# Message products of a graph layer formed inside the edge loop, and scaled per node afterwards

**Profiler page.** One profiled execution on the slowest core, in us unless ns is written; L12 is line 12 of the kernel. 1 busy time (PEld: TensorE's weight loads), 2 busy tenths in 40 slices (PEclk: granted clock), 3 DMA queues, 4 the chain that ended last, 5 costly groups with the idle time before them and its releaser, 6 DMA issues.

```text
span 1044.5 us, 18181 instructions
## 1 busy us (share of the span) xinstructions
PE 876.2 (84%) x5053; PEld 632.1 (61%) x5053; DVE 804.5 (77%) x1708; ACT 587.6 (56%) x1534; POOL 640.9 (61%) x818
## 2 busy tenths in 40 slices
PE   4989999999837877778777777777777989999998
PEld 3776778787624544444444444444446977888886
DVE  6764788888648899898988988988887776986441
ACT  2655999998436666666666666666663223322221
POOL 4605787887677777777777777777770156762000
PEclk9999999999967787887878888787888999999999
DMA  9922344434477888888888888887871662210020
GB/s 287 262 84 91 127 155 147 152 139 153 157 257 245 250 251 253 248 249 254 246 252 251 243 256 246 250 251 246 257 226 59 210 194 84 82 31 1 1 96 28
DMA packets 112092, 189.90 MB, mean 182 GB/s; under 512 B 18187, under 2 KB 80734, under 8 KB 111990
## 3 DMA queue, kind: packets, MB, share of 16 engines
q0 software_dynamic: 38992, 129.87, 39.0%
q1 hardware_dynamic: 69718, 55.57, 17.6%
q10 hardware_dynamic: 3280, 3.28, 0.9%
HBM read 154.21 MB, written 34.44 MB: 181 GB/s over the span
## 4 chain that ended last, share of the span: by engine, by line
PE 42%; POOL 36%; issue 13%; DVE 4%; DMA 3%; ACT 1%; SPq 0%; DVEq 0%; ACTq 0%; POOLq 0%
POOL big L1426 35%; PE ps L2366 8%; PE ps L2353 8%; PE ps L922 5%; PE ps L933 2%; PE ps L910 2%; PE ps L961 2%; PE ps L986 2%; PE ps L2317 2%; DMA agg_scratch<-big 2%; PE ps L856 2%; PE ps L1007 1%; PE ps L836 1%; PE ps L973 1%; PE ps L1008 1%
## 5 line engine op out<-in xcount | busy, mean ns | idle before, releaser
L1426 POOL DMA_INDIRECT big<-kv_scratch,src_i x392 | 371.0, 947 | 119.2 <-issue 119.2
L1622 PE MATMUL ps<-wmix,edge 128*64 128x256 f32 x784 | 138.7, 486 | 41.1 <-DVE wmix L1811 21.5
L1605 PE MATMUL ps<-edge 64*128 64x256 f32 x784 | 151.1, 518 | 16.7 <-DMA edge<-q_scratch 12.6
L1751 DVE TENSOR_TENSOR big<-big,ps 128x1024 f32<-128x1024 f32 x98 | 119.5, 1219 | 48.6 <-DMA big<-kv_scratch,src_i 44.1
L1605 PEld LDWEIGHTS ps<-edge 64*128 64x128 f32 x784 | 89.2, 244 | 57.6 <-issue 43.4
L1622 PEld LDWEIGHTS ps<-wmix,edge 128*64 128x64 f32 x784 | 62.0, 168 | 97.9 <-DVE wmix L1811 47.1
L1758 DVE TENSOR_REDUCE ps<-big 128x32 f32<-128x1024 f32 x98 | 119.5, 1219 | 0.1
L1811 DVE TENSOR_TENSOR wmix<-big,ps 128x1024 f32<-128x1024 f32 x98 | 114.9, 1212 | 1.0 <-PE ps L1622 1.0
L1501 ACT ACTIVATE edge<-edge 128x64 f32<-128x64 f32 x392 | 102.9, 334 | 0.0
L2279 ACT ACTIVATE big<-ps,fb 128x256 f32<-128x256 f32 (+2 forms) x104 | 39.4, 461 | 99.8 <-PE ps L2353 99.8
L2353 PE MATMUL ps<-big 128*128 128x256 f32 (+2 forms) x416 | 88.7, 368 | 2.8 <-ACT big L2266 2.8
(11 more groups left out here) (348 smaller groups left out, 1783.2 us busy)
## 6 DMA issues: line engine op xcount, KB each, us to landing
edge<-q_scratch SPq DMA_DIRECT2D x196, 64.0 KB
big<-kv_scratch,src_i POOLq DMA_INDIRECT x392, 4.0
edge<-key_scratch SPq DMA_DIRECT2D x98, 64.0 KB
agg_scratch<-big SPq DMA_DIRECT2D x16, 252.0 KB
xn_scratch<-big ACTq DMA_DIRECT2D x5, 640.0 KB, 5.5
mix_scratch<-big SPq DMA_DIRECT2D x25, 128.0 KB, 1.7
big<-xn_scratch SPq DMA_DIRECT2D x25, 128.0 KB, 2.6
edge<-in_x SPq DMA_DIRECT2D x24, 128.0 KB, 2.2
```

Of the source, the lines that this page charges most:

```text
L1426: pool.indirect_dma_start(kv_slots[s][:, k, :], None, kv_d[0:N, :], bass.IndirectOffsetOnAxis(ap=src_i[:, e:e + 1], axis=0)).then_inc(got[ ...
L1605: ins = pe.matmul(qr_ps[g % 2][:, (2 * hg + k) * D:(2 * hg + k + 1) * D], ohT[64 * hg:64 * hg + 64, g % 2, k * P:(k + 1) * P], qwin[64 * h ...
L1622: ins = pe.matmul(sums_of(g)[64 * hg:64 * hg + 64, :], oneh[:, s, k, hg * 64:hg * 64 + 64], msg[:, g % MRING, 2 * hg + k, :], start=(k == ...
L1751: dve.tensor_tensor(k_rows, k_rows, qr_ps[g % 2].rearrange("p (k d) -> p k d", d=D), ALU.mult).then_inc(pr, 1)
```

**Timings so far.**

- time, median of 3: 1044.84 us (1044.63 to 1049.03)
- profiled execution: 1046.2 us, span 1044.5 us
- TensorE busy: 876.2 us (84%)
- VectorE busy: 804.5 us (77%)
- GpSimd busy: 640.9 us (61%)
- ScalarE busy: 587.6 us (56%)
- chain that ended last: PE 42%, POOL 36%, issue 13%, DVE 4%, DMA 3%

**Computes.**

```
# 3125 nodes of width 256 (8 heads of 32), 50000 edges of 3 types, 6 node types
xn   = layernorm(x)
K, Q, V = projections of xn by node type
for t in range(3):                       # edge types
    Ke, Ve = K[src] @ Wa[t], V[src] @ Wm[t]          # per head, 32 x 32
    s  = (Ke * Q[dst]).sum(-1) / sqrt(32) * pri[t]   # only edges of type t
    w  = softmax(s over ALL edges of type t)
    msgs += w * Ve
agg  = segment_sum(msgs, dst)
x    = x + layernorm(agg + xn) * g + b + mix(xn)     # mix: linear attention and a two-layer block
y    = layernorm(x)
wgt  = y @ wr + br ; the top half of the nodes is selected
x    = x + y + (selected: wgt * (gelu(y @ w1 + b1) @ w2 + b2))
```

**Patch.** The sums of a group go to a two-slot buffer; as soon as three groups are there, TensorE multiplies them by the three message matrices, each type apart, inside the edge loop, and SyncE stores 3 KB per window row (`products_scratch`). After the loop the factors are turned and spread by node with small products (which batch a node's row came from is found by comparing batch numbers). Heads and tails are scaled by VectorE before the totals, which go to a table of their own. A node's 3 KB row is fetched, multiplied by its 24 factors and its three types added on VectorE; GpSimd adds the totals to the node's input. FFN weights and the rows of the mix block are loaded during the loop.

```diff
-        ustore = big.take(NG, C, 2 * KW)
+        u_buf = big.take(2, C, CG * 2 * KW)
+        p_buf = big.take(2, PW)                  # PW = ETY * D
 ...
+                def store_products(ck):          # sync, in the edge loop
+                    n, at = columns(ck), W_AT + ck * CR
+                    sp.wait_ge(pk, 2 * ck + 2)
+                    sp.dma_start(sum_d[at:at + n, :], p_buf[0:n, ck % 2, :]).then_inc(p_st[ck % 2], 16)
 ...
+                def keep_products(step):         # scalar, in the edge loop
+                    ck, half = step // 2, step % 2
+                    act.wait_ge(pp, step + 1)
+                    if half == 0:
+                        at_least(act, p_st[ck % 2], 16 * (ck // 2))
+                    keep_part(columns(ck), ck % 2, half).then_inc(pk, 1)
 ...
+                def multiply(to, u, n, types):   # tensor
+                    for j, t in enumerate(types):
+                        for ch in range(C):
+                            ins = pe.matmul(to[0:n, (j * C + ch) * P:(j * C + ch + 1) * P],
+                                            u[:, ch, 0:n * ETY].rearrange("p (m t) -> p m t", t=ETY)[:, :, t],
+                                            bd_m[:, t, :], start=True, stop=True)
+                    return ins
+                def products_by_type(step):
+                    ck = step // 2
+                    pe.wait_ge(ue, CG * ck + chunk_groups(ck))
+                    at_least(pe, pk, step)
+                    multiply(ps[0], u_buf[:, ck % 2, :, :], columns(ck), ((0, 1), (2,))[step % 2]).then_inc(pp, 1)
 ...
                 for b in range(-1, NB - 1):
 ...
                     target_rows(2 * b + 1)
                     turn_sums(2 * b - 4)
+                    for step in steps_at(2 * b - 4):
+                        products_by_type(step)
 ...
-                for ck in range(NCK):            # tensor, after the loop
-                    k, n, at = ck // (UN // CG), chunk_groups(ck) * RW, ck % (UN // CG) * CR
-                    for ch, scaled in enumerate((sc_first, sc_second)):
-                        pe.wait_ge(scaled, k + 1)
-                        for t in range(ETY):
-                            ins = pe.matmul(ps[4 + ck % 4][0:n, ch * P:(ch + 1) * P], stg[k % 2][:, ch, t, at:at + n],
-                                            bd_m[:, t, :], start=(t == 0), stop=(t == ETY - 1))
 ...
+                def scaled_halves(rows_in, event, done):     # vector
+                    v = rows_in[0:HW, :, :].rearrange("p m (j d) -> p (m j) d", d=DK)
+                    ch(dve.tensor_tensor(v, v, hgf_ps.rearrange("p (j d) -> p j d", d=1).to_broadcast([HW, 2 * TH, DK]), ALU.mult))
+                    v = rows_in[0:HW, :, :]
+                    ch(dve.tensor_tensor(v[:, :, 0:D], v[:, :, 0:D], v[:, :, D:2 * D], ALU.add))
+                    dve.tensor_tensor(v[:, :, 0:D], v[:, :, 0:D], v[:, :, 2 * D:3 * D], ALU.add).then_inc(done, 1)
+                def scaled_rows(i):
+                    k = i % PG
+                    dve.wait_ge(pg_in[k], 16 * (i // PG + 1))
+                    v = pg[:, k, :].rearrange("p (j d) -> p j d", d=DK)
+                    dve.tensor_tensor(v, v, f_sb[:, i, :].rearrange("p (j d) -> p j d", d=1).to_broadcast([P, TH, DK]), ALU.mult
+                                      ).then_inc(fsc, 1)
+                def two_types(i):
+                    dve.tensor_tensor(v[:, 0:D], v[:, 0:D], v[:, D:2 * D], ALU.add).then_inc(fsa, 1)
+                def three_types(i):
+                    dve.tensor_tensor(v[:, 0:D], v[:, 0:D], v[:, 2 * D:3 * D], ALU.add).then_inc(fsb, 1)
 ...
                     gained(b)
+                    scaled_rows(a + 2)
+                    two_types(a + 2)
                     with_rows(a)
                     ffn_stats(a)
+                    three_types(a + 2)
                     with_rows(b)
                     ffn_var(a)
+                    scaled_rows(b + 2)
 ...
-                for k in range(NU):              # vector, after the loop
-                    scale(dve, k, 0).then_inc(sc_first, 1)
-                    scale(dve, k, 1).then_inc(sc_second, 1)
 ...
+                def add_totals(t):               # gpsimd
+                    pool.wait_ge(tg_in[k], 16 * (t // GR + 1))
+                    pool.tensor_tensor(xn[:, k, :], xn[:, k, :], tg[:, k, :], ALU.add).then_inc(xt, 1)
```

More of the change, by code:

```diff
@@ L51 @@
 CR = CG * RW
[L52 to L63, removed]
+HW = NHG // 2
+W_AT = 1
+PR = W_AT + NHG * WN
+PW = ETY * D
+LOADS = 4 + len(MIX_PARTS) + 6
+FIRST = 512 // (ETY * H)
+LOAD_AT, BATCH_AT = 8, 43
+GR, XR = 6, 6
+PG, PG_FREE = 8, 3
 F = 4 * D
@@ L244, in build @@
         big.reset()
-        ustore = big.take(NG, C, 2 * KW)
-        kv_at = big.at
+        u_buf = big.take(2, C, CG * 2 * KW)
+        p_buf = big.take(2, PW)
+        fb_at = big.at
+        fw1 = big.take(C, F)
+        fw2 = big.take(FJ, D)
+        rows_c = big.take(NT, D)
+        xn = big.take(GR, D)
+        pg = big.take(PG, PW)
+        in_batch = pg[:, PG_FREE:PG, :].rearrange("p a b -> p (a b)")[:, 0:NT * P]
+        gb = big.take(3, D)
+        xo2 = big.take(D)
+        assert big.at <= KV_AT
+        kv_at = KV_AT
+        big.reset(kv_at)
         kv = big.take(RING_BIG, EG, 2 * D)
@@ L286, in build @@
         fb_oh = big.take(BT, KW + 1)
-        rows_c = edge.take(NT, D)
-        selT = edge.take(C, ETY, P)
+        edge.take(NT * D)
         sel96 = edge.take(TH)
+        hg_sel = edge.take(NHG)
+        fac = edge.take(P)
+        facT = edge.take(TH)
+        bat_f, bat_i = edge.take(NT), edge.take(NT).bitcast(I32)
         mneg = edge.take(1)
@@ L314, in build @@
         base_f = vecs["L0_mix_b2"][:, 0:NHG + 1]
-        heads, tails, total = wqT, w1T, w2T
-        big.reset()
+        heads, tails = edge.take(2, PW), edge.take(2, PW)
+        total = edge.take(2, D)
+        tg = edge.take(GR, D)
+        f_sb = edge.take(NT, TH)
+        assert edge.at <= NT * D
+        edge.reset()
+        big.reset(kv_at)
         cols_c = big.take(C, NP)
-        ga, xn = big.take(GR, D), big.take(GR, D)
-        gb = big.take(3, D)
+        fh = big.take(2, FJ, GT * P)
         x3 = big.take(XR, D)
-        xo2 = big.take(D)
         sm3, mv3, rs3 = big.take(3, 6), big.take(3, 2), big.take(3, 2)
         sm4, mv4, rs4 = big.take(3, 6), big.take(3, 2), big.take(3, 2)
-        fh = big.take(2, FJ, GT * P)
+        zrow = pg[0:1, 0, :]
+        limit, room = big.take(1), big.take(1)
+        flip_i, top_i, digit_i, theta_i = (big.take(1).bitcast(I32) for _ in range(4))
+        counts, enough = big.take(15), big.take(15)
+        digits_i, cand_i, bits_i = (big.take(15).bitcast(I32) for _ in range(3))
+        big.reset(0)
         tri3 = big.take(P)
-        limit, room = big.take(1), big.take(1)
-        digits_i, cand_i, bits_i = (big.take(15).bitcast(I32) for _ in range(3))
-        flip_i, top_i, digit_i, theta_i = (big.take(1).bitcast(I32) for _ in range(4))
         reach = big.take(15, NT)
-        counts, enough = big.take(15), big.take(15)
         marks = big.take(2, NT)
@@ L1344, in build @@
             s_baseT = sem("bases_turned")
+            pp, pk, p_st = sem("products_ps"), sem("products_kept"), pair("products_stored")
+            s_zst = sem("zero_rows_stored")
+            s_bat, s_batst, s_batin, s_inb = (sem(n) for n in (
+                "batches_of_nodes", "batches_stored", "batches_spread", "batches_marked"))
+            s_loaded = sem("closing_rows_and_weights_in")
+            s_facT, s_facTk, s_hgf, s_fp, s_fk = (sem(n) for n in (
+                "factors_turned", "factors_turned_kept", "factors_of_halves", "factors_of_nodes", "factors_of_nodes_kept"))
+            fb_u, fb_x, fb_y, fb_st, fb_done = (sem(n) for n in (
+                "fb_sums_ready", "fb_products", "fb_products_kept", "fb_products_stored", "fb_done"))
             vd, pd = sem("edge_step"), sem("edge_pool_step")
+            assert [s.num for s in table_sems] == list(range(table_sems[0].num, table_sems[-1].num + 1))
+            for s in table_sems:
+                nc.release_semaphore(s)
+            stage_no[0] += 1
             fb_a, fb_b, fb_c, fb_d, fb_e, fb_f1, fb_g = (sem(n) for n in (
@@ L1369, in build, with chunk_groups, steps_at, stored_at @@
             qr_ps = [psum[:, (4 + 2 * u) * 512:(6 + 2 * u) * 512] for u in range(2)]
-            fac_ps = [ps[7][:, 0:ETY * NB], ps[0][:, 0:ETY * NB]]
+            zt_ps = ps[7][0:TH, 0:NB]
+            facT_ps = ps[7][:, 64:64 + TH]
+            hgf_ps = ps[7][0:HW, 128:128 + 2 * TH]
+            fac_ps = [ps[3][:, 0:FIRST * TH], ps[1][:, D:D + (NT - FIRST) * TH]]
             def in_range(g):
                 return 0 <= g < NG
+            def chunk_groups(ck):
+                return min(CG, NG - ck * CG)
+            def steps_at(g):
+                return [s for s in range(2 * (NCK - 3)) if CG * (s // 2) + 4 + s % 2 == g]
+            def stored_at(g):
```

(178 more changed lines are left out.)

402 lines of the change are left out of this document (212 added, 190 removed).

**Predicted.** GpSimd's gathers were to pace the edge loop and VectorE's added passes the FFN tiles; 1044.8 + 32 - 9 - 7.5 gave 1060 us with rounding, range 1036 to 1082.

**Effect.** Change in run time: +9.7%.

The changed kernel takes 1148.98 us (median of 9 runs, 1145.74 to 1153.7), against 1048.35 us for the kernel before (median of 10 runs, 1044.63 to 1049.89): a ratio of 1.0972, 95% interval 1.0951 to 1.0994. It is slower by some 100 us; 1060 us was forecast. The profiled execution took 1150.65 us with a span of 1148.9 us.

What follows compares the result with a forecast made beforehand.

Steps and rivals of the forecast that it cites:

- The step that failed: Edge loop: products add about 6 us per 50 on TensorE, which fits below GpSimd's gathers at 10 us a batch.
- The prediction's 3 us: Edge loop: allowance of 3 us for a longer loop, because VectorE is at 89%.
- The removed stage: Between last rows' arrival (783 us) and first full-width FFN product (861.86): scaling, products, row stores leave; VectorE 7 or 8 us earlier.
- VectorE's added passes: FFN: one 768-wide multiply and two sums add 1.8 us a tile, near 6.0 us each; 32 us extra over twenty tiles.
- 120 us less 20 times 4.1: FFN: twenty tiles forecast at 120 us against some 88, with a tile before about every 4.1 us.
- The 9 us of slack: FFN: about 9 of the extra 32 us fall into slack that VectorE had ahead of TensorE.
- 32 less 9 less 7.5: After the loop: 32 us of extra tile time, less 9 of VectorE slack, less 7.5 for the earlier start.
- The strongest way to the other side: FFN: VectorE's passes fill waits for GpSimd's roots, TensorE stays fed, the stage's 15 us come through: 1030 us; faster 0.20.

**Why the prediction was wrong.**

The direction was right (slower), the size was not: 1060 us was forecast, with 1082 as the upper end, and the kernel took 1149.

**The step that failed is the edge loop.** The prediction added the products' busy time to TensorE, found that it fits below the gathers, and allowed 3 us for a longer loop. The loop grew by 82 us. The work did fit (with the circle gone TensorE was busy 41.56 of 50 us there); an order did not. ScalarE's copy of a chunk of products waits until the store of the chunk two earlier has freed one of two slots. SyncE issues that store only after key loads and four target-window loads of a later batch, and the key loads wait for ScalarE. The store then takes 4.8 to 6.2 us to land in the chain, and ScalarE stands idle, 111.1 us in all. Each stall delays the next key loads, so the circle never catches up, and through the messages it stops GpSimd, whose gathers had set the pace.

**The main cause is shown by moving the stores alone.** With each store one batch (some 10 us) earlier in SyncE's order, and the same bytes and work, the kernel took 1083.05 us in place of 1148.98: 66 of the some 100 us lost come back. It also shows that neither 12.6 MB of added stores nor the products on TensorE made the bulk: both stayed. They may well make the 14.7 us by which that loop is still longer than before; gathered rows on its chain came 5.7 to 9.9 us after their issue, where the last ones had taken 3.98. That part was not isolated. The prediction's 3 us were too few even with the circle gone.

**The removed stage was priced about right.** The prediction expected the first normalised tiles 7 or 8 us sooner after the loop; the trace shows 9.3 us (48.5 for 57.8 us from the last messages), and 7.0 with the store moved. Long as the removed stage was, a store, two fetches, totals, a second store and a second fetch remain, and 25 small products that spread the factors by node were added, 11.9 us on TensorE, which the prediction had not priced.

**VectorE's added passes cost what was said, but they did not set the pace alone.** The prediction put 1.8 us more per tile on VectorE, and the three passes take 0.94, 0.42 and 0.50 us. It made of them near 6.0 us a tile and 32 us more for twenty tiles; its own figures, 20 times 1.8 us, or 120 us less 20 times 4.1, give 36 to 38. The stretch from the first to the last normalised tile grew by 29.4 us (131.3 for 101.9). That the two lie close is in part luck. With the passes left out for tiles 5 to 24 the stretch lost only 8 us, with GpSimd's fetch and addition of totals left out 14; with both out it was 100.5 us again, the old value. GpSimd's work for a tile, which the prediction did not add up, filled the stretch: 22.4 of 23.1 us over two pairs of tiles, 5.8 us a tile. VectorE, with GpSimd's totals out of the way and busy 58.59 of 60 us, let a pair through every 10.2 us, 5.1 us a tile. Some of that difference is VectorE's own, for one of its passes is shorter without GpSimd's additions, as the last section shows. Relieving one of two nearly full engines shows the other.

**The 9 us of slack that were set against this were not there.** VectorE's lead over TensorE was credited with 9 us; from the last normalised tile to the end the kernel takes 94.4 us after and 92.2 before, so a late last tile cost its full delay and 2.2 us more. The lead was not used up: TensorE's last turn of a tile starts at 959.4 us before and 1063.4 after, 7.1 and 8.9 us behind the start of the last normalisation. Without the loop the prediction's sum, 32 less 9 less 7.5, is 15.5 us; the measured one is 29.4 + 2.2 - 9.3 = 22.3.

**The strongest way to the other side did not come.** It had VectorE's new passes fill its waits for GpSimd's roots and TensorE kept fed. TensorE was instead busy 103.9 of the 131.3 us from the first to the last normalised tile, where it had been busy 96.1 of 101.9. Of the 29.4 us more, 21.6 are idle; the other 7.8 are busy time for no more instructions (454 for 479), at a granted clock of 0.90 for 1.00. After one wait of 3.89 us for a tile sixteen products took 6.33 us, with a granted clock of 0.55 (near the lower of its two levels, 1.2 of 2.4 GHz), and the next sixteen 3.62 us at 1.00. So a late tile cost TensorE more than the wait.

**What to carry to other kernels.**

When work is moved into a stage that one engine paces, adding busy shares is half the check: follow each new buffer round, from its copy to its store to its next use, and ask which queue issues the store and what stands ahead of it there. If anything ahead waits for the engine that waits for the buffer, the circle sets the pace, and moving one issue by a batch can be worth more than all the work moved. And when work is added to one engine of a chain, add up its neighbours as well: here relieving one of two nearly full engines gave 8 or 14 us, both together 31.

**What was not expected of the hardware.**

VectorE's pass that normalises a tile takes longer while GpSimd adds totals. Its mean between 860 and 1060 us is 430 ns before, 596 ns with the store moved, and 406 ns with GpSimd's additions left out. One pair in the timeline of the kernel with the store moved (start us, us, engine, line):

```profile
911.59 0.41 DVE L2630 TENSOR_SCALAR big<-big 128x256 f32<-128x256 f32 x1 [0.45 <-POOL big L2371]
...
912.40 1.46 POOL L2363 TENSOR_TENSOR big<-big,edge 128x256 f32<-128x256 f32 x2
912.46 0.82 DVE L2630 TENSOR_SCALAR big<-big 128x256 f32<-128x256 f32 x1
```

The pass that starts inside GpSimd's additions takes 0.82 us, the one ahead of them 0.41. The Trainium skill, SBUF — State Buffer, in the section Who interferes with whom, says that such a VectorE operation in a two-port mode and GpSimd share one pair of ports, and that the one that comes second is blocked. The trace agrees that the two hinder each other, and it fits a block until the addition ends: in six such pairs of that trace the pass took 0.81 or 0.82 us and ended 0.15 or 0.16 us after the addition beside it (in one, the addition ended at 889.46 us and the pass at 889.61), however far into it the pass had started. The pass lost 0.41 us, less than the 0.66 us that this addition still had to run, so part of the pass's own 0.41 us must fit beside the addition. In which mode the pass ran no run here shows.
